# Scan states in SBUF, the product by C in place, and ten GpSimd products of 32 instead of four, in a Mamba block on Trainium2

### What is the reference?

```
dt = softplus(dt_in @ W_dt.T + b_dt)
A = -exp(A_log)
dA  = exp(einsum('btd,ds->btds', dt, A))
dBu = einsum('btd,bts->btds', dt * xc, Bm)
def step(h, inp):
    dA_t, dBu_t, C_t = inp
    h = dA_t * h + dBu_t
    y = einsum('bds,bs->bd', h, C_t)
    return (h, y)
y = ys + xc * D_skip
y = y * silu(z)
out = rmsnorm(y @ W_out.T) * ln_w + res
```

### What was edited?

The list of pairs whose product GpSimd makes grows from four to ten of 32. Every scan now writes its state to the SBUF slot of the product, and VectorE's product, too, is made there in place: it reads the state from SBUF and C from SBUF, where it read the state from PSUM. The scan, not the product, now waits for the slot to be free. ScalarE's next decay waits for the scan alone.

```diff
-POOL_PAIRS = (3, 12, 24, 29)
+POOL_PAIRS = (1, 4, 7, 10, 13, 17, 20, 23, 26, 29)
 ...
-                    if by_pool(w - 2):
-                        act.wait_ge(s_h, n * PAIRS + (w - 1 + H_CREDIT))
-                    else:
-                        act.wait_ge(s_pr, n * ND + (dve_prods(w - 1) + PROD_CREDIT))
+                    act.wait_ge(s_h, n * PAIRS + (w - 1 + H_CREDIT))
 ...
-                    if by_pool(w):
-                        dve.wait_ge(s_sum, n * PAIRS + (summed_through(w - SLOTS) + SUM_CREDIT))
+                    dve.wait_ge(s_sum, n * PAIRS + (summed_through(w - SLOTS) + SUM_CREDIT))
                     decay = hbank[:, w % 2, :, :]
-                    state = prod[:, w % SLOTS, :, :] if by_pool(w) else decay
+                    state = prod[:, w % SLOTS, :, :]
                     nc.vector.tensor_tensor_scan(wide(state), wide(decay), wide(drive[:, (n * PAIRS + w) % DRIVES, :, :]), 0.0,
                                                  ALU.mult, ALU.add).then_inc(s_h, 1)
                     between(w)
                     if not by_pool(w):
 
                         row_there(dve, s_c, n, w)
-                        dve.wait_ge(s_sum, n * PAIRS + (summed_through(w - SLOTS) + SUM_CREDIT))
                         dve.wait_ge(s_h, n * PAIRS + (w + 1 + H_CREDIT))
-                        nc.vector.tensor_tensor(prod[:, w % SLOTS, :, :], decay,
+                        nc.vector.tensor_tensor(state, state,
                                                 c_sb[:, w % 4:w % 4 + 1, :].to_broadcast([P, 2, GT]),
                                                 ALU.mult).then_inc(s_pr, 1)
```

### Where does the old version spend its time?

The page is one execution under the profiler, slowest core; times in us unless marked ns, Lnnn a source line. Parts: engine busy times, 40 slices in busy tenths (PEclk is TensorE's granted clock), DMA queues, the critical chain, the costliest instruction groups (busy, mean ns, idle before and its releaser), DMA issues.

```text
span 2473.2 us, 21985 instructions; the slowest of 8 cores (2458.9 to 2473.2 us)
## 1 busy us (share of the span) xinstructions
PE 1535.0 (62%) x7092; PEld 1036.3 (42%) x7092; DVE 2230.4 (90%) x1669; ACT 1549.7 (63%) x2363; POOL 1480.2 (60%) x740
## 2 busy tenths in 40 slices
PE   5002776868686868684660056676768686868655
PEld 2001344545454545454530034454545454545454
DVE  3898799999999999998889969999999999999997
ACT  2893566666666666667669835656565656565643
POOL 0003577777777777776630048776767677777774
PEclk8555897979797979797785588888988888888867
DMA  5000344444444444448630015444444444444443
GB/s 139 34 0 0 107 142 140 134 146 138 145 138 148 138 147 141 142 145 158 159 120 8 0 32 154 134 142 137 145 139 143 143 139 146 139 144 141 142 144 94
DMA packets 171164, 298.48 MB, mean 121 GB/s; under 512 B 20248, under 2 KB 38168, under 8 KB 170024
## 3 DMA queue, kind: packets, MB, share of 16 engines
q1 hardware_dynamic: 171048, 297.07, 39.8%
HBM read 287.46 MB, written 9.54 MB: 120 GB/s over the span
## 4 chain that ended last, share of the span: by engine, by line
DVE 50%; ACT 18%; PE 13%; issue 12%; POOL 4%; DMA 2%; SPq 1%; DVEq 1%; POOLq 0%; ACTq 0%
DVE psum L1570 29%; DVE prod L1578 6%; ACT arena L1077 6%; DVE arena L1431 5%; ACT psum L1249 4%; DVE prod L1570 4%; PE psum L762 2%; PE psum L790 2%; PE psum L869 2%; PE psum L817 2%; POOL xT L1366 2%; POOL drive L1349 1%; DVE psum L1504 1%; DMA arena<-x 1%; ACT arena L1196 1%
## 5 line engine op out<-in xcount | busy, mean ns | idle before, releaser
L1349 POOL TENSOR_TENSOR drive<-arena 128x1024 f32<-128x1024 f32 x512 | 1202.1, 2359 | 353.0 <-DVE psum L1570 325.9
L1570 DVE TENSOR_TENSOR_SCAN psum<-psum,drive 128x1024 f32<-128x1024 f32 x448 | 1025.5, 2289 | 67.3 <-POOL drive L1349 41.7
L1249 ACT ACTIVATE psum<-arena,amat 128x512 f32<-128x512 f32 x1024 | 664.4, 683 | 411.7 <-DVE prod L1578 367.1
L869 PEld LDWEIGHTS psum<-ident,prod 128*128 128x128 f32 x4096 | 505.5, 151 | 189.8 <-issue 104.1
L1578 DVE TENSOR_TENSOR prod<-psum,arena 128x1024 f32<-128x1024 f32 x448 | 546.9, 1221 | 37.6 <-PE psum L869 1.1
L869 PE MATMUL psum<-ident,prod 128*128 128x128 f32 x4096 | 546.5, 288 | 43.5 <-DVE prod L1578 43.4
L1431 DVE CUSTOM_DVE_ANT_0 arena<-arena 128x4096 f32<-128x4096 f32 x64 | 280.8, 4424 | 12.0 <-ACT arena L1077 10.5
L1366 POOL TENSOR_TENSOR xT<-xT,arena 128x512 f32<-128x512 f32 x32 | 39.3, 1277 | 376.2 <-DVE arena L1466 376.2
L762 PE MATMUL psum<-raw,cdiag 128*128 128x512 f32 x448 | 251.1, 660 | 10.4 <-ACT raw L1144 10.4
L1077 ACT ACTIVATE arena<-arena,nm,x1c 128x4096 f32<-128x4096 f32 x64 | 242.7, 3792 | 12.0 <-DVE num L1431 11.9
L1338 POOL TENSOR_TENSOR prod<-prod,arena 128x1024 f32<-128x1024 f32 x64 | 150.2, 2346 | 95.8 <-DVE prod L1570 95.8
(11 more groups left out here) (151 smaller groups left out, 1761.2 us busy)
## 6 DMA issues: line engine op xcount, KB each, us to landing
arena<-bc_rows SPq DMA_DIRECT2D x1024, 256.0 KB, 3.6
arena<-x SPq DMA_DIRECT2D x32, 256.0 KB, 10.2
arena<-x_rows SPq DMA_DIRECT2D x8, 1024.0 KB, 7.1
out<-osb SPq DMA_DIRECT2D x32, 256.0 KB, 3.9
win<-win_t SPq DMA_DIRECT2D x1, 1024.0 KB, 12.0
bc_rows<-arena SPq DMA_DIRECT2D x16, 64.0 KB, 3.0
wout<-wout_t SPq DMA_DIRECT2D x1, 512.0 KB, 4.6
wx<-wxp SPq DMA_DIRECT2D x1, 256.0 KB, 8.1
```

Of the source, the lines that this page charges most:

```text
L869: last = nc.tensor.matmul(ybank[:, kk, m * P:(m + 1) * P], prod[:, w % SLOTS, kk, m * P:(m + 1) * P], ident[:], start=False, stop=(w % NS ...
L1249: nc.scalar.activation(hbank[:, w % 2, kk, :], dt_sb[:, q, k, :], ACT.Exp, scale=amat[:, k, s:s + 1]).then_inc(s_da, 1)
L1349: nc.gpsimd.tensor_tensor(drive[:, (n * PAIRS + w) % DRIVES, :, :], u_sb[:, q, 2 * half:2 * half + 2, :], b_sb[:, w % 4:w % 4 + 1, :].to_b ...
L1570: nc.vector.tensor_tensor_scan(wide(state), wide(decay), wide(drive[:, (n * PAIRS + w) % DRIVES, :, :]), 0.0, ALU.mult, ALU.add).then_inc( ...
```

### What were the times without the change?

| | |
|---|---|
| time, median of 2 runs | 2476.91 us (2472.89 to 2480.93) |
| span of the profiled execution (slowest core) | 2473.2 us |
| its own range over the eight cores | 2458.9 to 2473.2 us |
| VectorE busy | 2230.4 us, 90% |
| ScalarE busy | 1549.7 us, 63% |
| TensorE matmul busy | 1535.0 us, 62% |
| GpSimd busy | 1480.2 us, 60% |
| chain of waits, share by engine | VectorE 50%, ScalarE 18%, TensorE 13%, issue 12%, GpSimd 4% |

### What was predicted before the run?

VectorE bounded the scan stage before; after, GpSimd's 104.1 us and VectorE products' 26.8 us in turn make 130.9 us a group, a 2621 us floor. Scan delays of 5 us a group give 2700 us, range 2560 to 2850.

### What happened to the run time?

The edit cost 12.7% of the run time.

The kernel takes 2785.11 us (median of 2 runs, 2784.30 to 2785.92) where it took 2476.91 us: a ratio of 1.127, 95% interval 1.123 to 1.131, 308 us slower.

A forecast was written before the change was run, and what follows sets the result against it.

The forecast's parts named there:

- these turns: Scan stage: VectorE's 22 products with two SBUF operands and GpSimd's SBUF instructions exclude each other, 130.9 us in a group.
- The floor: Scan stage: GpSimd's 104.1 us plus VectorE products' 26.8 us, 9.0 us a group over before; at least 2621 us.
- The delay of the scans: VectorE in the scan stage: a product that finds a drive under way delays the scans behind it, estimated 5 us a group.
- The removed work: VectorE in the scan stage: six products of 1.22 us leave it in each group, 7.3 us, and go to GpSimd.
- the strongest way to the other side: Scan stage: engines overlap freely, VectorE stays the bound, 16 times 7.3 us saved, 2360 us; chance of faster 0.22.
- ScalarE's earlier release: ScalarE's decays in the scan stage: worth little, as decays held up the scan for only 1.2 us in 240.

### Why was the prediction right, and which of its terms were off?

**The main cause is that VectorE's product reads two SBUF operands, and such a product and a GpSimd instruction that reads SBUF take turns; GpSimd is busy with such instructions for 101 to 103 of 120 us in the scan stage.** The prediction assumed these turns and forecast 2700 us; the kernel takes 2785, where it took 2477. With only the first operand of the product put back in PSUM, and ScalarE's wait with it, the kernel took 2591 us, 194 us less (its products leave the state out, so it is a timing alone). In a second pair of kernels, with ten GpSimd pairs and the wait for a free slot left ahead of VectorE's product as before, the one whose scan writes the state to SBUF, over its drive, took 2640.9 us, and the one that keeps it in PSUM 2444.4, 196.5 us less. The products last 2105 ns in the mean in the kernel after and 1222 with one operand back in PSUM, and the drives 2809 ns and 2357. The trace shows the mechanism one product at a time: 204 of 352 took over 1.35 us, and each of them ended 1.08 or 1.09 us after the end of the one GpSimd instruction that ended meanwhile.

The Trainium skill ("SBUF — State Buffer", in "SBUF: two separate sides" and "Who interferes with whom") says that such a pair excludes each other for a whole instruction, and that a VectorE instruction with one SBUF input, outside the modes that use both ports, does not take part. The traces agree on both: the longest product took 3.41 us, which is its own 1.22 and 2.19 of a 2.36 us drive, and the scans, with one operand in PSUM, stayed at 2.28 us beside the same drives.

**The floor.** The prediction let GpSimd's own work in a group, 104.1 us, and VectorE's 22 products, 26.8 us, follow one another: 130.9 us, for a floor of 2621 us. The kernel with the state in SBUF and the wait for a free slot left ahead of the product took 2641 us, 20 us above it. It is a floor and no more: with four GpSimd pairs the same sum gives 2514 us, and that kernel took 2737, of which the wait for a slot explains some 47; there VectorE itself was busy 91% of the span, its 28 products in a group standing for GpSimd again and again (1842 ns in the mean).

**The delay of the scans was sized too large, and a wait was left out.** On top of the floor the prediction put 5 us in a group, 80 us in all, for scans held up behind a waiting product. Where the wait for a free slot stayed ahead of the product, the kernel was 20 us above the floor, so this term came to little over 1 us in a group. What the prediction did not price is the second cause: as the scan now writes to the product's slot, it must wait for the slot, where only the product waited before. Before, VectorE scanned while TensorE caught up. With ten pairs this wait took the kernel from 2442 to 2591 us with the operand in PSUM, 149 us, and the scans stood 266.7 us behind TensorE's sums; with both operands in SBUF, from 2641 to 2785, 144 us. With four pairs it cost 47 us (2519 against 2472). So the group grew by 19.3 us (308 us over 16), where 9.0 and 5 were forecast. That 2700 came within 85 us of 2785 is in part luck: one term was 60 us too large, and one of 144 us was missing.

**The removed work.** The prediction let VectorE save 7.3 us in a group, 117 us in all, if the engines overlap freely, and gave 2360 us as the strongest way to the other side. The ten pairs alone, with the state still in PSUM, took 2442 us, a gain of 30 us. The work did leave VectorE: in such a kernel, with GpSimd's drive wait moved as well (2444 us), its busy time was 115 us shorter than before, but 83 us came back as idle time, most of it ahead of scans that waited for their decay.

**ScalarE's earlier release** was held to be worth little. No run moved that wait alone, so this stays open. So does TensorE's part in the wait for slots: its mean granted clock from 780 to 1020 us was 0.79 and 0.81 in the kernel after and 0.86 and 0.87 before, and the matmuls that add the products took 298 ns in the mean against 288. No run separates this from the order of the work.

The steps add up: 2471.5 us before; ten pairs -30; the slot wait ahead of the scan +149; the second operand in SBUF, with ScalarE's earlier release and the write in place, +194; that makes 2785 us. With four GpSimd pairs there is no step for the pairs, and the other two are +47 and +218.

### What carries over to other kernels?

Ask of every VectorE product beside a busy GpSimd how many of its operands lie in SBUF: with one of its operands in PSUM it took 1.22 us here, and with both in SBUF 2.1 us in the mean. When a result is written to the buffer that its consumer will fill, the wait for that buffer moves from the consumer to the producer; here that alone was worth 144 to 149 us with ten GpSimd pairs, and 47 with four. And when a duration grows while the shape stays, look for a wait inside it: VectorE's busy share here went from 90% to 87% while its 352 products took 311 us more than 352 times 1.22.

### What did the runs show of the hardware?

- A stretched VectorE product was held for one GpSimd instruction at most: in each of the 204 exactly one ended, the product ended 1.08 or 1.09 us later, and the longest was 3.41 us, under 1.22 and 2.36 together. No second GpSimd instruction passed it, although drives stood one right behind the other.
- Either engine can be the one that stands still. When the product was there first, the drive was longer: drives rose from 2359 to 2809 ns in the mean, 232 of 512 took over 2.40 us (before none), and the longest was 3.41 us, its own 2.36 and 1.05 of a product.
- Writing the scan's state to SBUF in place of PSUM changed its duration by nothing that matters: 2279 against 2289 ns.
